# Clearing the slot table of a vision transformer with routed experts from a larger source, and waiting for it later

### What does this kernel compute?

```python
def reference(x, ...):
    h = _L0_tok_ref(x, ...)                 # patches, two blocks (rmsnorm, attention, gated FFN), rmsnorm
    h = _layernorm(h + _L0_attn_ref(h, ...), axis=-1)
    h = _layernorm(h + _L0_ffn_ref(h, ...), axis=-1)
    return h

def _L0_ffn_ref(x, ...):                    # per token: 2 of 8 experts
    topk_vals, topk_idx = jax.lax.top_k(logits, K)
    gates = jax.nn.softmax(topk_vals, axis=-1)
    ...
    gathered = jnp.take_along_axis(expert_stack, idx_flat[:, :, None], axis=1)
    mixed = jnp.sum(gathered * gates_flat[:, :, None], axis=1).reshape(B, T, d)
    return x + mixed
```

### Which lines change?

The tile of zeros grows from 4 to 258 words for each of the 128 partitions. The clearing DMA then writes each partition's 1,032 words as four pieces of 258 words (1,032 bytes) where it wrote 258 pieces of 4 words (16 bytes). GpSimd's wait for the cleared table moves from ahead of all its steps to the first scatter of image 0.

```diff
+ZERO_PARTS = 4
...
-        zeros = sb("zeros", [128, BC], U32)
+        zeros = sb("zeros", [128, all_slots // (128 * ZERO_PARTS)], U32)
...
             sp.wait_ge(zeros_ready, 1)
-            sp.dma_start(slot_token.rearrange("(p n c) o -> p n (c o)", p=128, c=BC),
-                         zeros[:, None, :].to_broadcast([128, all_slots // (128 * BC), BC])).then_inc(table_cleared, 16)
+            cleared = all_slots // (128 * ZERO_PARTS)
+            sp.dma_start(slot_token.rearrange("(p n c) o -> p n (c o)", p=128, c=cleared),
+                         zeros[:, None, :].to_broadcast([128, ZERO_PARTS, cleared])).then_inc(table_cleared, 16)
...
             pool.memset(zeros[:, :], 0).then_inc(zeros_ready, 1)
-            pool.wait_ge(table_cleared, 16)
             pool.wait_ge(consts_ready, 1)
...
                 if piece == 0:
+                    if i == 0:
+                        pool.wait_ge(table_cleared, 16)
                     pool.wait_ge(slot_step[s], (i // SLOTS + 1) * SLOT_STEPS)
```

### Where does the old version spend its time?

The page is one execution under the profiler, slowest core; times in us unless marked ns, Lnnn a source line. Parts: engine busy times, 40 slices in busy tenths (PEclk is TensorE's granted clock), DMA queues, the critical chain, the costliest instruction groups (busy, mean ns, idle before and its releaser), DMA issues.

```text
span 3318.0 us, 83272 instructions
## 1 busy us (share of the span) xinstructions
PE 2793.2 (84%) x30568; PEld 2353.4 (71%) x30568; DVE 2373.1 (72%) x7585; ACT 1706.5 (51%) x3422; POOL 978.3 (29%) x1075
## 2 busy tenths in 40 slices
PE   1489999999999999999999999999998499997000
PEld 0367888888888888888888888888886399996000
DVE  1258888888888888888888888888886444443555
ACT  0145655666556665566565665566664254553221
POOL 0002222222222222222222222222221255553776
PEclk6689999999999999999999999999997599999555
DMA  9800111111111111111111111111100166666333
GB/s 57 39 1 21 21 24 23 27 22 24 22 29 21 21 24 22 29 21 21 24 23 28 21 24 22 25 26 21 24 7 6 28 156 165 163 166 123 102 102 97
DMA packets 156195, 151.30 MB, mean 46 GB/s; under 512 B 67776, under 2 KB 118272, under 8 KB 155744
## 3 DMA queue, kind: packets, MB, share of 16 engines
q1 hardware_dynamic: 119728, 111.98, 20.9%
q0 software_dynamic: 21952, 28.29, 4.1%
q10 hardware_dynamic: 14192, 6.46, 0.7%
HBM read 111.38 MB, written 35.23 MB: 44 GB/s over the span
## 4 chain that ended last, share of the span: by engine, by line
PE 68%; DVE 8%; ACT 8%; issue 5%; POOL 4%; DMA 3%; another core or an unknown queue 3%; POOLq 0%; SPq 0%; DVEq 0%
PE misc L1052 9%; PE misc L1090 8%; PE scoresT L997 8%; PE misc L1217 5%; PE misc L960 5%; PE misc L924 5%; PE misc L939 4%; DVE nm L1342 4%; PE misc L1102 4%; PE misc L1064 3%; PE misc L1037 3%; POOL ptw L730 2%; ACT ptw L795 2%; PE scoresT L1188 2%
## 5 line engine op out<-in xcount | busy, mean ns | idle before, releaser
L1342 DVE TENSOR_REDUCE nm<-scores 99x4 f32<-99x788 f32 x768 | 750.4, 977 | 122.4 <-PE scores L985 113.1
L682 POOL TENSOR_TENSOR rn<-ms,minus_half 99x2 f32<-99x2 f32 (+1 forms) x384 | 308.9, 804 | 1781.5 <-DVE ms L1290 1101.4
L795 ACT ACTIVATE ptw<-scoresT 99x792 f32<-99x792 f32 x768 | 636.0, 828 | 179.8 <-PE scoresT L997 162.6
L997 PE MATMUL scoresT<-q_lo,k_lo 32*99 32x198 f32 x3072 | 343.0, 266 | 5.4 <-DVE nm L1342 3.2
L960 PE MATMUL misc<-hT,wp 128*128 128x198 f32 x1536 | 330.4, 346 | 19.3 <-DVE q_hi L1362 18.1
L985 PE MATMUL scores<-k_lo,q_lo 32*99 32x198 f32 (+1 forms) x3072 | 340.3, 267 | 0.0
L691 POOL DMA_INDIRECT slot_token<-toku,slotu x256 | 253.0, 988 | 282.6 <-DVE toku L1477 224.1
L1090 PE MATMUL misc<-hT,wp 128*115 128x198 f32 x1536 | 313.8, 342 | 1.6 <-DVE hT L1307 1.6
L1052 PE MATMUL misc<-ptw,va 99*32 99x198 f32 (+1 forms) x6144 | 308.6, 341 | 2.4 <-issue 2.3
L997 PE MATMUL scoresT<-q_hi,k_hi 32*99 32x198 f32 x2048 | 269.1, 291 | 47.1 <-ACT va L789 19.1
L960 PEld LDWEIGHTS misc<-hT,wp 128*128 128x128 f32 x1536 | 254.3, 192 | 56.3 <-issue 53.9
(11 more groups left out here) (175 smaller groups left out, 6135.8 us busy)
## 6 DMA issues: line engine op xcount, KB each, us to landing
imgs<-in_img SPq DMA_DIRECT2D x64, 594.0 KB, 6.1
wp<-in_experts SPq DMA_DIRECT2D x58, 320.0 KB, 3.3
wp<-in_experts SPq DMA_DIRECT2D x59, 258.0 KB
slot_rows<-ptw SPq DMA_DIRECT2D x58, 256.0 KB, 3.6
stream_rows<-srows SPq DMA_DIRECT2D x64, 99.0 KB
out_rows<-ptw SPq DMA_DIRECT2D x197, 32.0 KB
ptw<-stream_rows ACTq DMA_DIRECT2D x98, 64.0 KB
slot_token<-toku,slotu POOLq DMA_INDIRECT x256, 3.6
```

What stands on the lines that cost most here:

```text
L682: pool.tensor_tensor(rn[s][:, 0:width], ms[s][:, 0:width], minus_half[:, 0:width], ALU.pow).then_inc(rn_ready[s], 1)
L795: act.activation(pt[m % 2][:, 2 * p:2 * p + 2, :, :], both_heads(scoresT_all), ACT.Exp, scale=SCALE).then_inc(exp_done, 1)
L997: mm = pe.matmul(scoresT[e][0:HT, k * TP:(k + 1) * TP], key[s][r:r + HK, g, k * HT:(k + 1) * HT], q[s][r:r + HK, g, :], start=(part == 0), ...
L1342: dve.tensor_reduce(nm[m % WIDE][:, :, p // 2, j:j + 2, HD].rearrange("p k e -> p e k"), both_heads(scores_all)[:, :, :, 0:T], AX.X, ALU.m ...
```

### What were the times without the change?

| | |
|---|---|
| time, median of three runs | 3312.61 us (3309.9 to 3314.76) |
| the profiled execution, its own time | 3320.16 us |
| its span in the trace | 3318.0 us |
| TensorE busy (matmuls) | 2793.2 us, 84% |
| VectorE, ScalarE, GpSimd busy | 2373.1 us, 1706.5 us, 978.3 us |
| TensorE busy in 500 to 1000 us | 487.06 of 500 us |
| first scatter into the slot table starts | 268.4 us |
| mean granted clock of TensorE | 0.921 |

### What happened to the run time?

The edit saved 3.3% of the run time.

The changed kernel takes 3204.93 us, the median of four runs (3202.77 to 3205.86), against 3313.69 us for the kernel before: a ratio of 0.9672, with a 95% interval of 0.9655 to 0.9688, or 108.8 us less. The forecast was 3207 us, between 3195 and 3220.

What follows compares the result with a forecast made beforehand. The prediction took the start of the first stage to be bounded by the clearing of the table. Its sum was 3312.6 - 107.4 (earlier first root) + 1.5 (third image) = 3206.7, say 3207 us, between 3195 and 3220.

Steps and rivals of the forecast that it cites:

- The clearing holds the first power on GpSimd, and 107.4 us go with it: Start of first stage: GpSimd's first root waits for the cleared table until 128.34 us; it would start at 20.9, 107.4 less.
- The image load queued behind the clearing is a second hold on the same stretch: Start of first stage: the third image's load, issued at 17.03 us, is held too; TensorE meets its landing at 131.06 us.
- The later wait is part of what removes the stop: GpSimd's wait moves to the first scatter, near 160 us, long after the shortened clearing; with larger pieces it removes both holds.
- The third image lands near 25 us, where it is wanted at 23.7 us, and 1.5 us come back: TensorE's third image, behind the shortened clearing, lands at perhaps 25 us but is wanted at 23.7, adding about 1.5 us.
- A clearing in larger pieces takes 5 to 10 us, at the rate of the images: Table clearing at the start: an estimated 5 to 10 us in larger pieces by the image's rate, against 126.1 us before.
- The clock's pattern could fall otherwise by 10 us: TensorE's granted clock in the start-up, 1.00 then 0.61 in 20 us windows, may fall otherwise, 10 us or so either way.
- The rival, a half clock that persists through a start without the pause: Start-up: half clock persists and early image loads contend with the clearing, losing all 107 us; about 3320 us, slower chance 0.01.
- the small pieces are what is slow: Table clearing at the start: 516 KB take 126.1 us while an image of 594 KB takes 6.1 us, so small pieces are slow.

### Why the prediction held, and where a step missed

The main cause is the length of the DMA that clears the slot table. In 16-byte pieces it took 126.1 us from issue to landing, in 1,032-byte pieces 15.0 us, so that the table is clear at about 17 us, before anything asks for it. With the larger pieces alone, GpSimd still waiting ahead of its first step, the kernel took 3205.17 us, as fast as with both parts of the change (3204.93 us). With the wait moved alone it took 3304.74 us beside 3306.26 us for the kernel before: nothing.

- *The clearing holds the first power on GpSimd, and 107.4 us go with it.* Right. The first power came 108.3 us earlier (128.34 to 20.08 us), and the median fell by 108.8 us. The 0.9 us that the forecast lacks are mostly the second image's, which the clearing also slowed: it landed 17.7 us after its issue before and 13.6 us after, and the first mean is ready at 19.92 us instead of 20.86. Behind the first power the rest of the stage keeps its order and nearly its pace: TensorE was busy for 487.19 of 500 us in a stretch of the full pipeline, against 487.06 before.
- *The image load queued behind the clearing is a second hold on the same stretch.* Right. With the wait moved alone GpSimd started at 22.59 us and TensorE then stood 96.70 us, until 121.97 us, for the third image. Two waits end within 3 us of each other here, at 128.34 and 131.06 us in the kernel before, so taking away the longer one uncovers the other.
- *The later wait is part of what removes the stop.* Not so. The table is clear at about 17 us and the first mean is ready at 19.92 us, so the wait costs nothing in either place. By the forecast's own figure for the shortened clearing, 5 to 10 us from an issue at 2.1 us, it would be clear well ahead of the first mean too.
- *The third image lands near 25 us, where it is wanted at 23.7 us, and 1.5 us come back.* This term missed. TensorE took up the third image at 21.11 us with no idle time, 4.2 us after its issue at 16.95 us. The landing was put too late: 2 us were added for a place behind the clearing, which was done by about 17 us. The time at which the image is wanted was misread too: 131.06 us is when TensorE got it in the kernel before, after 1.35 us of waiting, not when it was ready for it. Without this term the sum, taken from the 3313.69 us that the kernel before measured beside the changed one, is 3206.3 us, about 1 us above the time.
- *A clearing in larger pieces takes 5 to 10 us, at the rate of the images.* It took 15.0 us from issue to landing, and this cost nothing. Most of it went by behind the loads ahead of it in the queue: the second image, the last of them, itself took 13.6 us to land, and the traffic was 408 GB/s in 8 to 11 us and 306 GB/s in 11 to 14 us.
- *The clock's pattern could fall otherwise by 10 us.* The dip fell alike: 0.61 in 170 to 190 us before, 0.59 in 60 to 80 us after, each some 40 to 60 us behind the first power. The start did not: after its long stop TensorE was granted 0.50 in 120 to 130 us, the lower of its two levels, against 1.00 at the start of the changed kernel, and the third image's first four matmuls took 1.69 us where they took 0.86 us in the changed kernel. The rival, a half clock that persists through a start without the pause, did not come: the clock was 1.00 in 20 to 40 us and 0.96 in 40 to 60 us.

That the sum came within about 2 us is in part luck. The 107.4 us were read from an execution of 3320.16 us, slower than every timed run of the kernel before, and taken from a median of 3312.61 us. The two profiled executions lie 117.3 us apart, 9.0 us of it behind the first power, for which the sum had no term; only the medians, 108.8 us apart, bring it so close. The two runs with one part of the change each were made where the kernel before took 3306.26 us; there the clearing in 16-byte pieces took 116.7 us, and the larger pieces were worth 101.1 us.

What makes the 16-byte pieces slow isn't their number alone, as the forecast's words "the small pieces are what is slow" could be read. Half the number at twice the size (32 bytes) already gave 3212.54 us, 94 of the 101.1 us. The same 32-byte pieces shifted by 16 bytes, so that each straddles two aligned blocks of 32 bytes if the table begins on such a block, gave 3262.49 us. One rule fits these runs: a write that leaves such a block part-filled is dear, and a write of whole blocks is much cheaper. No row shows the addresses, so the rule is inferred. The changed kernel's own pieces are not whole blocks either, as 1,032 is no multiple of 32; but 512 pieces have 1,024 ends in all, against 33,024 pieces of 16 bytes that each leave a block part-filled.

The Trainium skill's page "DMA: Bandwidth & Descriptors" (Specifications) says that transfers under 512 B make the DMA engine read, modify and write. The trace shows a high cost for 16 bytes and for shifted 32 bytes, but aligned 32-byte pieces are under 512 B as well, and the whole table landed 24.1 us after its issue with them, against 15.0 us in 1,032-byte pieces; in these runs the large step in cost lies not at 512 B, and the measurement decides. The Trainium skill's page "Collectives: The Full Stack" (Rules for kernel authors) asks for buffers aligned to 32 bytes, to prevent a read-modify-write; the two 32-byte runs, 24.1 against 76.0 us, agree with that in the cost of the alignment, here for a plain DMA. That the engine or the memory reads such a block back is not shown here: no row shows the reads.

Open is how much of the cost lies in neighbours that follow each other. With 16-byte pieces written every other one first, in two DMAs, the clearing ended near 86 us, between 128 us for the plain order and 26 us for 32-byte pieces in whole blocks.

### What carries over to other kernels?

A DMA that only clears or fills can stop a whole kernel through what stands behind it: look at its time from issue to landing beside that of a load of similar size (126.1 us for 516 KB against 6.1 us for 594 KB), and make its pieces larger before moving any wait; where they must stay small, try whole aligned blocks (32 bytes here, 24.1 us against 76.0 us for the same pieces shifted by 16 bytes). Where a wait ends a long stop, look for the next wait that ends at nearly the same time. Here one cause held both: moving a single wait gained nothing, and shortening the cause gained all.

### What did the runs show of the hardware?

The price of a piece can be estimated from the landing times, once the traffic shows when the clearing takes over. Windows of the kernel before:

```profile
11.00:14.00 3.00, 2.30 (x8) 2.21 (x9) 2.79 (x14) 0.00 (x0) 0.00 (x0) 1.00 1.37 278
14.00:17.00 3.00, 3.00 (x10) 2.47 (x8) 1.19 (x6) 0.00 (x0) 0.00 (x0) 1.00 1.93 4
```

The traffic falls from 278 to 4 GB/s, so the clearing runs from about 13 us. To 128 us that is 115 us for 33,024 pieces; shared evenly by sixteen engines, this makes 56 ns a piece on its engine, as an estimate and an average. By the same working it is, for the 16,512 shifted pieces of 32 bytes (13 to 78 us) 63 ns; for the 16-byte pieces in every-other order (13 to 86 us) 35 ns; for the aligned pieces of 32 bytes (13 to 26 us, the second image among them) at most 13 ns. By this a straddling piece costs about as much as one 16-byte piece, not as two. The DMA share is 1.93 in the second window while the data crawls at 4 GB/s: here the busy share of the DMA engines says nothing of bytes moved.

A second queue did not set the images free. With the clearing in 16-byte pieces issued from ScalarE, an image took up to 27.5 us to land, where the median was 5.5 us, and the kernel kept about half of the loss (3260.12 us, between 3306.26 for the kernel before and 3205.17 with the larger pieces alone). The Trainium skill's page "DMA: Bandwidth & Descriptors" (Issuing engines are not separate DMA queues) says that transfers started from different engines run on the same sixteen DMA engines and interleave; the slow images agree with it.
